# Quantisation factors of the last layer: divided between GpSimd and VectorE

### What does this kernel compute?

```python
def rmsnorm(x):
    var = jnp.mean(jnp.square(x), axis=-1, keepdims=True)
    return x * jax.lax.rsqrt(var + 1e-06)

def activation_quant(x):
    scale = 127.0 / jnp.clip(jnp.max(jnp.abs(x), axis=-1, keepdims=True), EPS, None)   # EPS = 1e-5
    return jnp.clip(jnp.round(x * scale), -128, 127) / scale

def bitlinear(x, w, b):                      # wq: w as -1, 0, 1 times a mean
    xq = activation_quant(rmsnorm(x))
    return jnp.einsum('bsi,oi->bso', xq, wq) + b

h = bitlinear(x, w1, b1)                     # 128 -> 512
h = jax.nn.gelu(h, approximate=False)
x = x + bitlinear(h, w2, b2)                 # 512 -> 128
# before it: y = layernorm(y + self attention); y = layernorm(y + attention over ctx, 6404 rows);
#            y = layernorm(y + relu(y @ w1 + b1) @ w2 + b2);  x = x + y
```

### What does the change do?

GpSimd keeps two of its eight operations: mean square plus 1e-6, and its power -0.5. VectorE computes maximum times root, its reciprocal, the dequantisation factor and the quantisation factor, immediately ahead of the operations that use the factor. All these operations are 128 rows by 1 element. The power -1.0 on GpSimd becomes a reciprocal on VectorE.

```diff
-            def quantisation(k, t, width):
+            def norm(k, t, width):
                 pool.wait_ge(s_ok[k], t + 1)
-                r, q, f = rinv[:, k, t:t + 1], step[:, k, 0, t:t + 1], factor[:, k, t:t + 1]
-                far = float(np.sqrt(width))
-                chain.step(nc.gpsimd.tensor_scalar(r, ssq[:, k, t:t + 1], float(width * 1e-6), None, ALU.add))
-                chain.step(nc.gpsimd.tensor_tensor(r, r, root[:, 0:1], ALU.pow))
-                chain.step(nc.gpsimd.tensor_scalar(r, r, far, None, ALU.mult))
-                chain.step(nc.gpsimd.tensor_tensor(q, amax[:, k, t:t + 1], r, ALU.mult))
-                chain.step(nc.gpsimd.tensor_scalar(q, q, EPS, 1.0 / QMAX, ALU.max, ALU.mult))
-                chain.step(nc.gpsimd.tensor_tensor(f, q, whole[:], ALU.pow))
-                chain.step(nc.gpsimd.tensor_tensor(deq[:, k, t:t + 1], q, net.tern_scale[:, 0, k:k + 1], ALU.mult))
-                return nc.gpsimd.tensor_tensor(f, f, r, ALU.mult)
+                r = rinv[:, k, t:t + 1]
+                chain.step(nc.gpsimd.tensor_scalar(r, ssq[:, k, t:t + 1], 1.0 / width, 1e-6, ALU.mult, ALU.add))
+                nc.gpsimd.tensor_tensor(r, r, root[:, 0:1], ALU.pow).then_inc(norm_ok[k], 1)
...
                 t = tile_of(u, N4)
                 if t is not None:
-                    quantisation(0, t, D).then_inc(f0_ok, 1)
+                    norm(0, t, D)
                 t = tile_of(u, AMAX)
                 if t is not None:
-                    quantisation(1, t, F).then_inc(f1_ok, 1)
+                    norm(1, t, F)
...
+            def quantisation(k, t):                                  # VectorE
+                dve.wait_ge(norm_ok[k], t + 1)
+                r, q, f = rinv[:, k, t:t + 1], step[:, k, 0, t:t + 1], factor[:, k, t:t + 1]
+                chain.step(nc.vector.tensor_scalar(q, amax[:, k, t:t + 1], r, EPS, ALU.mult, ALU.max))
+                chain.step(nc.vector.reciprocal(f, q))
+                nc.vector.tensor_scalar(deq[:, k, t:t + 1], q, net.tern_scale[:, 0, k:k + 1], 1.0 / QMAX, ALU.mult, ALU.mult)
+                chain.step(nc.vector.tensor_scalar(f, f, r, QMAX, ALU.mult, ALU.mult))
...
                 t = tile_of(u, XR)
                 if t is not None:
-                    dve.wait_ge(f0_ok, t + 1)
+                    quantisation(0, t)
                     chain.step(nc.vector.tensor_scalar(xw[:], xf[:], factor[:, 0, t:t + 1], QMAX, ALU.mult, ALU.min))
...
                 t = tile_of(u, HQ)
                 if t is not None:
-                    dve.wait_ge(f1_ok, t + 1)
+                    quantisation(1, t)
                     chain.step(nc.vector.tensor_scalar(hw[:], h[:], factor[:, 1, t:t + 1], QMAX, ALU.mult, ALU.min))
```

More of the change, by code:

```diff
@@ L1818, in full_width_and_ternary @@
         step, factor, deq = sb("t_step", [P, 2, 2, T]), sb("t_factor", [P, 2, T]), sb("t_deq", [P, 2, T])
-        root, whole = sb("d_root", [P, T]), sb("d_whole", [P, 1])
+        root = sb("d_root", [P, T])
         stats, mv, rstd = sb("d_stats", [P, 4, 6]), sb("d_mv", [P, 4, 2]), sb("d_rstd", [P, 4])
@@ L1833, in full_width_and_ternary @@
         q0_ok, xqT_ps, xqT_sb, Fh_ps, pre_ok = (sem(f"t_{n}") for n in ("q0_ok", "xqT_ps", "xqT_sb", "Fh_ps", "pre_ok"))
-        gelu_ok, sq_ok, f1_ok, q1_ok, hqT_ps, hqT_sb = (sem(f"t_{n}") for n in ("gelu_ok", "sq_ok", "f1_ok", "q1_ok", "hqT_ps", "hqT_sb"))
+        gelu_ok, sq_ok, q1_ok, hqT_ps, hqT_sb = (sem(f"t_{n}") for n in ("gelu_ok", "sq_ok", "q1_ok", "hqT_ps", "hqT_sb"))
         var_ok, rstd_ok = [sem(f"d_var{i}_ok") for i in range(5)], [sem(f"d_rstd{i}_ok") for i in range(5)]
-        s_ok, f0_ok = [sem(f"t_s{i}_ok") for i in range(2)], sem("t_f0_ok")
+        s_ok, norm_ok = [sem(f"t_s{i}_ok") for i in range(2)], [sem(f"t_norm{i}_ok") for i in range(2)]
         Fo_ps, Fo_ok, done, stored = sem("t_Fo_ps"), sem("t_Fo_ok"), sem("t_done"), sem("t_stored")
@@ L1882, in _ @@
             nc.gpsimd.memset(root[:], -0.5).then_inc(masks, 1)
-            nc.gpsimd.memset(whole[:], -1.0)
             nc.gpsimd.memset(zero[:], 0.0)
```

### What did one profiled run look like?

The page is one execution under the profiler, slowest core; times in us unless marked ns, Lnnn a source line. Parts: engine busy times, 40 slices in busy tenths (PEclk is TensorE's granted clock), DMA queues, the critical chain, the costliest instruction groups (busy, mean ns, idle before and its releaser), DMA issues. The chain is left out here.

```text
span 1137.2 us, 20219 instructions
## 1 busy us (share of the span) xinstructions
PE 909.1 (80%) x6211; PEld 506.2 (45%) x6277; DVE 677.7 (60%) x1860; ACT 563.1 (50%) x983; POOL 279.2 (25%) x372
## 2 busy tenths in 40 slices
PE   5567899855678999999999984385699999999861
PEld 2443344333452332232323232245377677767751
DVE  8677787235665775776776325553456666665532
ACT  2656566733575554555555654140133565455431
POOL 9859985031000000000000010001102233323333
PEclk9868999976888999999999997587799999999885
DMA  3776653134657555555555310001000000000000
GB/s 111 172 143 183 193 168 109 49 114 172 227 176 195 144 159 136 152 158 154 142 162 147 82 33 20 28 1 47 0 1 1 4 1 3 4 3 1 3 3 5
DMA packets 90988, 102.46 MB, mean 90 GB/s; under 512 B 35736, under 2 KB 60252, under 8 KB 90396
## 3 DMA queue, kind: packets, MB, share of 16 engines
q1 hardware_dynamic: 90104, 101.26, 31.5%
q10 hardware_dynamic: 804, 0.20, 0.1%
HBM read 90.27 MB, written 10.96 MB: 89 GB/s over the span
## 5 line engine op out<-in xcount | busy, mean ns | idle before, releaser
L1121 DVE CUSTOM_DVE_ANT_0 bank<-bank,x_bias,x_top 128x640 f32<-128x640 f32 x256 | 212.4, 890 | 67.0 <-PE bank L1268 66.5
L1082 ACT ACTIVATE x_work<-bank 128x512 f32<-128x512 f32 x320 | 182.6, 600 | 123.4 <-PE bank L1372 106.6
L724 POOL TENSOR_SCALAR r_zero<-r_raw 128x1024 bf16<-128x1024 int32 (+1 forms) x56 | 139.6, 2512 | 22.3 <-DMA r_raw<-in_mask_Bx1xSxS_ik 17.2
L1370 PE MATMUL bank<-x_q_aug,x_keys_x 96*128 96x512 bf16 x320 | 123.9, 387 | 9.1 <-DMA x_q_aug<-x_top_rows 8.8
L1372 PE MATMUL bank<-x_bias_T,ident_b 128*128 128x512 bf16 x292 | 112.7, 386 | 0.0
L2198 PE MATMUL bank<-Z,d_probs_T 128*128 128x128 f32 x816 | 110.2, 278 | 2.1 <-DVE d_probs_T L2175 1.1
L1266 PE MATMUL bank<-x_keys_m,x_q_aug 96*128 x256 | 103.3, 405 | 9.3 <-DVE x_top L1121 4.4
L409 ACT ACTIVATE a_work<-bank 128x512 f32<-128x512 f32 (+3 forms) x192 | 85.2, 495 | 51.1 <-PE bank L651 42.3
L1483 POOL MEMSET f_w_in<- 128x768 f32 x1 | 0.7, 739 | 417.5 <-POOLq L74 417.5
L2294 PE MATMUL bank<-ZT,d_y_T 128*128 128x512 f32 (+1 forms) x208 | 101.7, 602 | 0.7 <-ACT d_y_T L1975 0.7
L2198 PEld LDWEIGHTS bank<-Z,d_probs_T 128*128 128x128 f32 x816 | 100.3, 193 | 4.1 <-DVE d_probs_T L2175 2.3
(11 more groups left out here) (381 smaller groups left out, 1527.1 us busy)
## 6 DMA issues: line engine op xcount, KB each, us to landing
r_raw<-in_mask_Bx1xSxS_ik SPq DMA_DIRECT2D x48, 512.0 KB, 3.7
x_bias_T<-scr_bias SPq DMA_DIRECT2D x80, 256.0 KB, 2.6
x_bias<-scr_mask SPq DMA_DIRECT2D x56, 320.0 KB, 3.2
x_raw<-in_mask_Bx1xSxS_ik SPq DMA_DIRECT2D x3, 2560.0 KB, 12.0
x_keys_x<-scr_k SPq DMA_DIRECT2D x80, 48.0 KB, 1.9
scr_k<-x_k_kept SPq DMA_DIRECT2D x14, 240.0 KB, 2.3
x_keys_m<-scr_k SPq DMA_DIRECT2D x14, 240.0 KB, 2.7
Z<-in_ctx SPq DMA_DIRECT2D x5, 640.0 KB
```

What stands on the lines that cost most here:

```text
L724: nc.gpsimd.tensor_scalar(self.zero[:, slot, 0:b - a], self.raw[:, n % 3, 0:b - a], 0.0, None, ALU.is_equal).then_inc(self.marked, 1)
L1082: nc.scalar.activation(probs[:, n % 8, :], bank[:, 1 + n % 3, :], ACT.Exp).then_inc(exp_done, 1)
L1121: nc.vector.tensor_tensor_reduce(out=m_bank(n), in0=m_bank(n), in1=bias[:, qt, :], scale=1.0, scalar=top[:, at:at + 1], op0=ALU.add, op1=A ...
L1370: nc.tensor.matmul(out, keys_x[:AUG, kt, j, :], q_aug[:AUG, GH * g + j, b * 512:(b + 1) * 512], start=True, stop=False)
```

### How fast was the old version?

| what | value |
|---|---|
| time, median of 3 runs | 1134.6 us (1134.06 to 1136.2) |
| the profiled execution, its own time | 1138.88 us |
| its span | 1137.2 us |
| PE busy | 909.1 us, 80% |
| DVE busy | 677.7 us, 60% |
| ACT busy | 563.1 us, 50% |
| POOL busy | 279.2 us, 25% |
| last pipeline, 860 to 1060 us: PE busy | 189.30 of 200 us |
| 1060 to 1084 us: PE busy, granted clock | 19.57 of 24 us, 0.86 |
| 1084 to 1110 us: PE busy, granted clock | 15.44 of 26 us, 0.84 |
| 1110 to 1137.2 us: PE busy, granted clock | 4.10 of 27.2 us, 0.50 |

### What happened to the run time?

Faster: a run takes 1.5% less time than it did.

The changed kernel takes 1116.66 us (median of 4 runs, 1115.75 to 1118.48) against 1134.33 us (4 runs, 1132.45 to 1136.2): ratio 0.985, 95% interval 0.9829 to 0.9872, 17.7 us less. The forecast was 1122.6 us, with a range of 1118.0 to 1128.5.

A forecast was written before the change was run, and what follows sets the result against it. The prediction took TensorE (PE) as almost always busy in the steady pipeline, and the tail as a chain of small stages. 6.3 steady + 7.0 tail - 1.3 VectorE = 12.0 us; 1134.6 - 12.0 = 1122.6 us, range 1118.0 to 1128.5.

The forecast's parts named there:

- The steady gap of 1.26 us: TensorE's idle time ahead of y2's transpose in five steady tiles of the last pipeline; claimed to close, giving 6.3 us.
- VectorE's added work: Ten steady quantisations of 0.8 us on VectorE, half replacing a wait for GpSimd; charged as a loss of 1.3 us.
- A quantisation in the tail: From GpSimd's start to VectorE's rounding, once attention runs out: 3.00 us claimed to become 1.75, saving 1.25 each.
- the four that feed VectorE directly: Four of six quantisations in the last 80 us; claimed to save 1.25 us each, 5.0 us together.
- Two that stand ahead of a gain: The other two quantisations in the last 80 us, ahead of GpSimd's gain; claimed 2.0 us each, 4.0 together.
- Together 9.0 us: Tail saving of six quantisations, 5.0 plus 4.0 us, less 2 for time filled by TensorE and ACT work: 7.0.
- The six places: The six quantisations in the last 80 us, claimed to save 9.0 us before 2 us is taken off.
- The sum, 12.0 us: Whole forecast gain: 6.3 us steady plus 7.0 us in the tail less 1.3 us for VectorE.
- The way to the other side: TensorE's gap moves to VectorE's next eviction, added pieces cost 8.0 us, tail gives 5.0: 1137.6 us; slower had chance 0.03.

### Why was the prediction right in its mechanism and wrong in a size?

The main cause of the measured fall is the second quantisation's factors. GpSimd works through its program in order, and in the kernel before their eight small operations, 2.92 us, stood ahead of the gain of the next tile's second layernorm, whose result, y2, TensorE transposes. Moving six of them to VectorE cut TensorE's waits for y2 from 15.5 to 5.2 us over the last pipeline. With the second quantisation alone divided, the last pipeline took 333.5 us, against 348.2 before and 332.8 with both; with the first alone divided, 347.7. The pieces of the 15.4 us are: 10.3 us of shorter waits for y2, 2.4 us of TensorE's clock, 4.0 us where a shorter quantisation feeds VectorE directly in the tail, less 1.5 us in the steady part; 0.2 us stay over. The steady part goes up to the fifth tile's output, the tail from there to the end; tiles are counted from 0, and xq and hq are the outputs of the first and the second quantisation.

Point by point:

- *The steady gap of 1.26 us closes, five times, 6.3 us; VectorE's added work costs 1.3 us.* The gap closed in full, but the five measured 1.15 to 1.26 us, 6.0 us in all. Net, the pipeline gained 4.5 us up to the fifth output, where 5.0 was forecast, so the charge for VectorE was a little small, 1.5 us by this sum: with only the second quantisation divided, first to fifth output took 142.05 us, with both 143.68, so the first one's four operations cost 1.6 us in four tiles. They stand behind y1's normalisation and ahead of the transpose of xq, which now waits 0.28 us a tile. The second one's cost nothing that shows: without the first one's the four tiles gained 5.3 us (147.37 to 142.05), and the closed gaps are 4.8 of it. The rest may be VectorE's rounding, which became faster (told at the end); that was not tried.
- *A quantisation in the tail goes from 3.00 to 1.75 us.* It went to 1.68 us. Measured by how much sooner the work behind them came, three of the four that feed VectorE directly gave 1.17, 1.31 and 1.33 us where 1.25 was forecast; that of tile 5 gave 0.22, because VectorE had a copy to do first and that copy waits for TensorE.
- *Two that stand ahead of a gain save 2.0 us each.* They saved 2.19 and 2.18 us: TensorE's wait went from 3.17 to 0.98 us in tile 6 and from 6.39 to 4.21 us in tile 7.
- *Together 9.0 us, "from which I take 2 because PE and ACT work partly fills the time won".* This is the step that failed. The six places gave 8.4 us, so of the 9.0 us only 0.6 was lost, not 2. And one term was missing, put at nothing without a reason, though the table of the kernel before has a granted clock of only 0.86 between 1060 and 1084 us: before, TensorE's wait of 3.17 us in tile 6 went with 6.8 us at half the clock; after, with a wait of 0.98 us, the clock did not fall, and that gave 2.4 us more (at the start of this y2's transpose the changed kernel was 12.02 us ahead of the old one, behind the slow stretch 14.41). The tail gave 10.9 us against the 7.0 forecast.
- *The sum, 12.0 us.* The last pipeline gave 15.4 us. The first timing had 17.7 us, a repetition 13.9 us (1119.18 against 1133.09 us); a ratio of 0.9864, which 15.4 us make, lies in the intervals of both. The median of the first timing fell 1.3 us below the forecast range, and no part of the change explains its last 2.3 us; 15.4 us less than 1134.33 would have lain inside the range, at 1118.9. So the size of the tail was wrong by 3.9 us, and that the time fell outside the range took some chance besides.
- *The way to the other side: TensorE's gap only moves to the next result that VectorE hands over.* A gap does move when only the order on GpSimd is changed: the wait for y2 went, 3.4 us of waits for hq came in four tiles, and that kernel gained 4.1 us in the trace and 0.32% in the medians. In the changed kernel it did not, since hq's factors came sooner too.

That the fall of the clock hangs on the gap is shown by an added delay of 2.5 us on GpSimd in tile 6 alone of the changed kernel: the gap became 3.47 us, the clock fell to 0.50 for 3.4 us and the tail grew by 3.9 us. The Trainium skill, "TensorE: Matmul & The Clock Gate", section "What's actually happening", names two clock levels, 1.2 GHz for the idle state and 2.4 GHz for the busy one; the granted clock of 0.50 and 1.00 and the feed-forward's eight matmuls, 1.92 us before and 1.06 us after, agree.

### What carries over to other kernels?

When several small results leave an in-order engine that is only a quarter busy, ask which of them the bottleneck waits for first, and what stands ahead of it in that engine's program; weigh the wait, not the engine's load. Moving the blocker behind may only move the gap to its own consumer, so try to shorten it too, and split first the site that blocks: the other site was a loss in the steady part and a gain in the tail, 0.7 us in all by the traces. Where a wait of TensorE is about to be shortened or made, look at the granted clock in the rows around it: here waits of 3.17 and 3.47 us cost another 2.4 and 1.4 us in slower matmuls.

### What did the runs show of the hardware?

- The clock's fall had no fixed length and no fixed place in the wait. After waits of 3.17 us (kernel before), 3.19 us (first quantisation alone divided) and 3.47 us (added delay), all for y2 in tile 6, it lay at half for 6.8, 3.4 and 3.4 us; it fell 0.9 and 0.3 us ahead of the end of the wait in the first two, and 1.0 us behind it in the third. In the same tile it stayed at 1.00 through a wait of 0.98 us for y2 and through one of 2.50 us for hq.
- VectorE's own rounding became faster when GpSimd's gain no longer ran beside it. Steady tiles, VectorE, first rounding operation on 128x512, before and after:

```profile
931.49 0.65 DVE L2153 TENSOR_SCALAR t_hw<-t_h,t_factor 128x512 f32<-128x512 f32 x1 [0.23 <-POOL t_factor L1912]
```

```profile
926.53 0.49 DVE L2154 TENSOR_SCALAR t_hw<-t_h,t_factor 128x512 f32<-128x512 f32 x1
927.05 0.43 DVE L2155 TENSOR_SCALAR t_hw<-t_hw 128x512 f32<-128x512 f32 x1
```

  It took 0.65 us in all five steady tiles before and 0.49 in all five after; the next one 0.56 and 0.43. Before, GpSimd's gain (0.45 us) ran at that moment; after, nothing did. The kernel in which only the order on GpSimd was changed, with VectorE's program as before, isolates it: its GpSimd was idle at that moment, and the same operation took 0.48 or 0.49 us in all five tiles:

```profile
928.92 0.48 DVE L2153 TENSOR_SCALAR t_hw<-t_h,t_factor 128x512 f32<-128x512 f32 x1 [2.32 <-POOL t_factor L1912]
```

  The Trainium skill, "SBUF — State Buffer", section "Who interferes with whom", says that VectorE's tensor_scalar and GpSimd can contend for one shared pair of SBUF ports, and that the one that comes second is then blocked for the whole of the other's instruction. The rows agree that there is a price, here 0.13 to 0.16 us an operation, but, as far as GpSimd's spans can tell, which are rough, not that it is a full block: the gain ended at 931.85, so blocked until then the operation that began at 931.49 would have taken 0.85 us, by an estimate from these rows, and it took 0.65.
- On 128x1 operands GpSimd's power takes 0.55 to 0.57 us and its other operations 0.19 to 0.25; VectorE's reciprocal and tensor_scalar take 0.16 to 0.21.
